# Two-layer attention and mixture-of-experts kernel: expert results scattered to token order, and one whole weight copy per tile

**Trace summary.** One profiled execution on the slowest core, in us unless ns is written; L12 is line 12 of the kernel. 1 busy time (PEld: TensorE's weight loads), 2 busy tenths in 40 slices (PEclk: granted clock), 3 DMA queues, 4 the chain that ended last, 5 costly groups with the idle time before them and its releaser, 6 DMA issues.

```text
span 2732.7 us, 64218 instructions
## 1 busy us (share of the span) xinstructions
PE 2058.7 (75%) x17604; PEld 1336.3 (49%) x17788; DVE 1719.0 (63%) x5052; ACT 1409.8 (52%) x3258; POOL 1128.9 (41%) x1397
## 2 busy tenths in 40 slices
PE   1899999898999947999179988888888882788000
PEld 0355455444555547999135544544455541677000
DVE  3777777777777524343478877877777754444444
ACT  0366666565666615777126655556555661566000
POOL 1112444343433354333533345445454325322776
PEclk9899999999999958999579999999999995899555
DMA  5232234222332032222334333433334303233222
GB/s 147 62 100 66 68 97 104 71 68 80 91 100 69 26 101 61 69 69 66 92 87 116 87 88 107 115 84 91 83 102 111 80 25 109 84 96 94 85 85 80
DMA packets 232254, 233.42 MB, mean 85 GB/s; under 512 B 31324, under 2 KB 211996, under 8 KB 223740
## 3 DMA queue, kind: packets, MB, share of 16 engines
q1 hardware_dynamic: 172608, 176.42, 24.3%
q0 software_dynamic: 17088, 35.03, 4.7%
q10 hardware_dynamic: 42300, 18.78, 2.4%
HBM read 127.76 MB, written 103.42 MB: 85 GB/s over the span
## 4 chain that ended last, share of the span: by engine, by line
PE 43%; DVE 19%; issue 13%; POOL 9%; ACT 6%; DMA 4%; ACTq 3%; SPq 1%; DVEq 1%; another core or an unknown queue 0%; POOLq 0%
PE o_ps L196 7%; DVE neg_max L493 6%; PE m_ps L218 5%; PE s_ps L1363 5%; PE m_ps L1373 5%; PE s_ps L180 5%; POOL last_got_sb L1213 4%; PE m_ps L213 4%; PE s_ps L178 3%; DMA k_stack<-stack_dram 3%; PE misc L238 2%; ACT probs L377 2%; ACTq L1410 1%; PE misc L297 1%; ACT x_hidden L1395 1%
## 5 line engine op out<-in xcount | busy, mean ns | idle before, releaser
L493 DVE TENSOR_REDUCE neg_max<-m_ps 128x1 f32<-128x384 f32 (+3 forms) x1408 | 861.9, 638 | 336.3 <-PE m_ps L218 283.3
L377 ACT ACTIVATE probs<-s_ps 128x1024 f32<-128x1024 f32 (+3 forms) x1024 | 693.5, 702 | 435.5 <-PE s_ps L180 411.6
L218 PE MATMUL m_ps<-k_stack,q_stack 128*128 128x128 bf16 (+3 forms) x1984 | 496.7, 307 | 0.0
L213 PE MATMUL m_ps<-causal_sb,ident_sb 128*128 128x128 bf16 (+2 forms) x1408 | 356.9, 253 | 173.1 <-DVE neg_max L493 106.8
L180 PE MATMUL s_ps<-q_stack,k_stack 128*128 128x384 bf16 (+3 forms) x1928 | 477.4, 299 | 0.0
L178 PE MATMUL s_ps<-ident_sb,causal_sb 128*128 128x128 bf16 x2048 | 412.9, 222 | 36.0 <-ACT probs L377 18.5
L196 PE MATMUL o_ps<-probs,v_aug 128*32 128x512 f32 (+3 forms) x4096 | 382.9, 446 | 0.6
L1200 POOL DMA_INDIRECT sorted_in<-route_rows,route_row x256 | 255.6, 998 | 174.3 <-DVE route_row L1043 107.0
L1395 ACT ACTIVATE x_hidden<-s_ps,x_tile_tail 128x128 f32<-128x128 f32 x828 | 243.7, 367 | 103.0 <-PE s_ps L1363 63.3
L213 PEld LDWEIGHTS m_ps<-causal_sb,ident_sb 128*128 128x128 bf16 x1408 | 138.8, 99 | 318.2 <-DVE neg_max L493 239.0
L1459 POOL COPY x_tile_w<-x_w 128x512 f32 (+1 forms) x278 | 151.1, 544 | 307.6 <-PE s_ps L1363 307.6
(11 more groups left out here) (205 smaller groups left out, 2829.0 us busy)
## 6 DMA issues: line engine op xcount, KB each, us to landing
q_stack<-stack_dram SPq DMA_DIRECT2D x64, 512.0 KB, 7.4
k_stack<-stack_dram SPq DMA_DIRECT2D x64, 512.0 KB, 9.1
stack_dram<-part SPq DMA_DIRECT2D x64, 384.0 KB
x_rows<-sorted_in SPq DMA_DIRECT2D x278, 64.0 KB, 1.8
sorted_out<-x_out ACTq DMA_DIRECT2D x278, 64.0 KB, 1.6
stack_dram<-part SPq DMA_DIRECT2D x64, 256.0 KB
stack_dram<-part SPq DMA_DIRECT2D x64, 128.0 KB
kept_dram<-route_shared SPq DMA_DIRECT2D x16, 256.0 KB, 2.3
```

Of the source, the lines that this page charges most:

```text
L213: mm(bank[:, :, keys - P:keys], W.ident16[:, :], W.causal[:, :].unsqueeze(1).to_broadcast([P, heads, P]), start=True, stop=False, skip_gro ...
L218: last = mm(bank[:, h - h0, :], A.q_stack[:, nxt, pair, qt * P:(qt + 1) * P], A.k_stack[:, nxt, half, pair, 0:keys], start=False, stop=(h ...
L377: do(A.probs[:, g % 4, :, 0:T - kt * P], W.s_ps[:, 2 * (g % 2):2 * (g % 2) + 2, 0:T - kt * P], ACT.Exp, scale=SCALE).then_inc(A.probs_read ...
L493: v.tensor_reduce(A.neg_max[:, ph, qt, h0:h0 + heads], W.m_ps[:, g % 2, 0:heads * (qt + 1) * P].rearrange("p (h k) -> p h k", h=heads), AX ...
```

**Starting point.**

| what | value |
|---|---|
| time, median of 3 runs | 2726.76 us (2725.78 to 2728.68) |
| the profiled execution | 2734.48 us, span 2732.7 us |
| whole span, busy | PE 75%, DVE 63%, ACT 52%, POOL 41% |
| experts of layer 0, 1050 to 1150 us | PE 100.00 of 100, ACT 76.68, DVE 39.99, POOL 36.36; granted clock 1.00 |
| 1100 to 1240 us | 74 additions of the output bias (L1441), one a tile |
| 1296 to 1420 us, into layer 1 | DVE idle 16.0 us ahead of L1236, waiting for the gathers |
| experts of layer 1, 2320 to 2420 us | PE 74.45 of 100, ACT 56.50, DVE 42.78; granted clock 0.89 |
| 2360 to 2480 us | 88 additions of the output bias (L1441) |
| last sweep, 2540 to 2640 us | PE 0, DVE 49.17 of 100, POOL 78.91 |
| last tiles' end to the end of the span | about 2533 to 2732.7 us |

**Computes.**

```python
x = x + _layernorm(_L0_attn_ref(_layernorm(x), ...))
x = x + _layernorm(_L0_ffn_ref(_layernorm(x), ...))   # silu, top 2 of 8, width 512
x = x + _layernorm(_L1_attn_ref(_layernorm(x), ...))
x = x + _layernorm(_L1_ffn_ref(_layernorm(x), ...))   # gelu, top 2 of 14, width 256
# the mixture of layer 1:
top2_p, top2_i = jax.lax.top_k(probs, 2)
w = top2_p / jnp.maximum(top2_p.sum(-1, keepdims=True), 1e-10)
hh = jax.nn.gelu(jnp.einsum('nd,edf->nef', x, w1) + b1, approximate=False)
all_out = jnp.einsum('nef,efd->ned', hh, w2) + b2
moe_out = w[:, 0:1] * all_out[n, top2_i[:, 0]] + w[:, 1:2] * all_out[n, top2_i[:, 1]]
result = jnp.clip(x + moe_out, -100.0, 100.0)
```

**Modification.** The expert results go by an indirect DMA on GpSimd straight to a buffer in token order (`token_out`). So each sorted row carries two more floats, its token and its expert's choice number, and VectorE works out a row index for each tile. The collections load both results of a batch element with one plain DMA; the eight gathers, their index copies and the table shifting (`result_rows`) are gone. GpSimd copies no w1 any more: w1, tail and the expert's number are one row of `X.weights` (1157 floats in layer 0, 643 in layer 1), copied whole by VectorE for even and by ScalarE for odd tiles. ScalarE issues no stores.

```diff
 def experts_tensor(pe, nc, R, X, W):
...
         if is_slot(R, s + 1):
             i = (k + 1) % 2
-            pe.wait_ge(X.w1_ready, c + 2)
+            pe.wait_ge(*copied(X, k + 1, i4))
             pe.wait_ge(X.turned_ready, c + 2)
...
 def experts_scalar(act, nc, R, X, W):
...
         if is_slot(R, s + 1):
-            act.wait_ge(X.tail_ready[(k + 1) % 2], X.before // 2 + i4 * 2 + (k + 1) // 2 + 1)
+            act.wait_ge(*copied(X, k + 1, i4))
             act.wait_ge(X.up_full, c + 2)
...
         if is_slot(R, s + 2) and k % 2 == 1:
             e = expert_of(act, R, s + 2)
-            act.wait_ge(*R.weights_there)
             if begun(c - 1):
                 act.wait_ge(X.out_ready, c - 1)
                 act.sem_inc(W.passed, 1)
-            nc.scalar.activation(X.tile_tail[:, (k + 2) % 4, :], X.tail[:, bass.ds(e, 1), :]
-                                 .rearrange("p a f -> p (a f)"), ACT.Copy).then_inc(X.tail_ready[k % 2], 1)
-        if is_slot(R, s - 2):
-            act.wait_ge(X.out_ready, c - 1)
-            act.sem_inc(W.passed, 1)
-            act.dma_start(W.sorted_out[bass.ds((s - 2) * P, P), :], X.out[:, (k - 2) % 4, :]
-                          ).then_inc(X.out_written[(k - 2) % 4], 16)
+            nc.scalar.activation(X.tile[:, (k + 2) % 4, :], X.weights[:, bass.ds(e, 1), :]
+                                 .rearrange("p a f -> p (a f)"), ACT.Copy).then_inc(X.copied[1], 1)
...
 def experts_vector(dve, nc, R, X, W):
...
-                v.tensor_copy(X.tile_tail[:, (k + 2) % 4, :], X.tail[:, bass.ds(e, 1), :]
-                              .rearrange("p a f -> p (a f)")).then_inc(X.tail_ready[k % 2], 1)
+                v.tensor_copy(X.tile[:, (k + 2) % 4, :], X.weights[:, bass.ds(e, 1), :]
+                              .rearrange("p a f -> p (a f)")).then_inc(X.copied[0], 1)
...
+            v.scalar_tensor_tensor(X.ids[:, b:b + 1], X.rows[:, (k - 1) % 8, C + 1:C + 2], X.tile[:, b, X.number:],
+                                   X.rows[:, (k - 1) % 8, C:C + 1], ALU.not_equal, ALU.add)
...
 def experts_gpsimd(pool, nc, R, X, W):
...
-            nc.gpsimd.tensor_copy(X.tile_w1[:, (k + 2) % 2, :], X.w1[:, bass.ds(e, 1), :]
-                                  .rearrange("p a f -> p (a f)")).then_inc(X.w1_ready, 1)
+        if is_slot(R, s - 1):
+            b = (k - 1) % 4
+            pool.wait_ge(X.out_ready, c)
+            pool.sem_inc(W.passed, 1)
+            pool.indirect_dma_start(W.token_out, bass.IndirectOffsetOnAxis(ap=X.ids[:, b:b + 1], axis=0),
+                                    X.out[:, b, :], None).then_inc(X.out_written[b], 16)
...
 def collect_load(sp, R, W, b, buf=0, bufs=1):
...
     sp.dma_start(R.kept[buf][:, :, :], W.kept[b].rearrange("(t p) c -> p t c", p=P)).then_inc(R.kept_loaded[buf], 16)
+    sp.dma_start(R.got[buf][:, :, :, :], W.token_out[bass.ds(b * (TOP * T), TOP * T), :]
+                 .rearrange("(t p j) c -> p t j c", p=P, j=TOP)).then_inc(R.got_loaded[buf], 16)
...
-def gather(pool, nc, R, W, b, turn, k, buf=0, bufs=1):
...
-def result_rows(dve, nc, R, W):
...
+def copied(X, k, i4):
+
+    return X.copied[k % 2], X.before // 2 + i4 * 2 + k // 2 + 1
```

More of the change, by code:

```diff
@@ L550, in body @@
         for slot in range(SLOTS):
-            if slot == 0 and has(n + 3) and layer == 1:
-                collect_index(dve, nc, Q, n + 3, turn)
             groups = schedule[slot] if has(n + 1) else []
@@ L698, in body @@
                 scatter(pool, nc, R, W, n - 3, cur, slot - 8)
-            if 1 <= slot <= 8 and has(n + 3) and layer == 1:
-                gather(pool, nc, Q, W, n + 3, turn, slot - 1)
             if slot == 13 and has(n + 3) and layer == 1:
@@ L754, in body @@
         if has(n - 2):
-            b, src = n - 2, R.total[:, :, :] if layer == 0 else R.rows[:, nxt, :, :]
+            b, src = n - 2, R.total[:, :, :] if layer == 0 else R.rows[:, nxt, :, 0:C]
             if layer == 1:
@@ L807 @@
 MAX_E = 14
+ROW = C + 2
 class Routing:
@@ L818, in __init__ @@
         self.layer, self.n, self.width = layer, experts, width
-        self.table_start, self.table_steps = table_steps, table_steps + 12 + 2 * (experts - 1)
+        self.table_start, self.table_steps = table_steps, table_steps + 8
         self.chunks = width // P
@@ L838, in __init__ @@
             "seen new rank hot_rank row_f row".split())
[L839 to L842, removed]
+        (self.got_stats, self.got_mean_var, self.got_rstd) = (bufs[name] for name in
+            "got_stats got_mean_var got_rstd".split())
+        (self.tiles, self.tiles_i, self.marks, self.table_f, self.table) = (bufs[name] for name in
+            "tiles tiles_i marks table_f table".split())
         (self.pad_row, self.passed, self.table_step, self.counts_full, self.tiles_ready,
@@ L847, in __init__ @@
             "marks_ready table_full table_ready pad_ready".split())
-        self.row_all, self.weight = (sb(name, [P, TILES, TOP]) for name in ("row_all", "weight"))
+        self.weight = sb("weight", [P, TILES, TOP])
         (self.place_step, self.choice_step, self.var, self.rstd_ready, self.eps_added, self.step, self.rows_ready) = (sem(name) for name in
@@ L866, in __init__ @@
                 "nt_ready mix_full sum_ready".split())
-        self.gathered = [ctx.enter_context(nc.semaphore(f"r{layer}_gathered{i}")) for i in range(layer + 1)]
+        self.got_loaded = [ctx.enter_context(nc.semaphore(f"r{layer}_got_loaded{i}")) for i in range(layer + 1)]
         self.kept_loaded = [ctx.enter_context(nc.semaphore(f"r{layer}_kept_loaded{i}")) for i in range(layer + 1)]
@@ L886, in routing_buffers @@
         got=[shared[:, 0:2 * TT, :].rearrange("p (t j) c -> p t j c", j=TOP)], kept=[shared[:, 2 * TT:3 * TT, :]],
-        rows=sb("rows", [P, NB, TT, C]), turned=sb("turned", [P, T]),
+        rows=sb("rows", [P, NB, TT, ROW]), turned=sb("turned", [P, T]),
         square_sum=sb("square_sum", [P, 2, TT]), rstd=sb("rstd", [P, 3, TT]),
@@ L945, in x_norm @@
         for t in range(TT):
-            out = R.rows[:, turn, t, :] if R.layer == 1 else R.normed[:, t, :]
+            out = R.rows[:, turn, t, 0:C] if R.layer == 1 else R.normed[:, t, :]
             last = nc.vector.tensor_scalar(out, A.x[:, b * TT + t, :], A.minus_mean[:, bass.ds(b * TT + t, 1)],
@@ L1042, in place @@
             dve.wait_ge(R.scattered, MOVES * b)
+        v.tensor_copy(R.rows[:, turn, :, C], W.token[:, bass.ds(b * TT, TT)])
+        v.tensor_copy(R.rows[:, turn, :, C + 1], R.best_f[:, :, 0])
         v.tensor_copy(R.row[:, turn, :, :], R.row_f[:, :, :]).then_inc(R.row_ready, 1)
-        v.tensor_copy(R.row_all[:, bass.ds(b * TT, TT), :], R.row_f[:, :, :]).then_inc(R.place_step, 1)
+        v.tensor_reduce(R.new[:, 0:E], R.chosen[:, :, 0:E].rearrange("p t e -> p e t"), AX.X, ALU.add).then_inc(R.place_step, 1)
         dve.wait_ge(R.place_step, step + 3)
-        v.tensor_reduce(R.new[:, 0:E], R.chosen[:, :, 0:E].rearrange("p t e -> p e t"), AX.X, ALU.add).then_inc(R.place_step, 1)
-        dve.wait_ge(R.place_step, step + 4)
         v.tensor_tensor(R.seen[:, 0:E], R.seen[:, 0:E], R.new[:, 0:E], ALU.add).then_inc(R.seen_ready, 1)
@@ L1098, in route_gpsimd_rows @@
     pool.wait_ge(R.rstd_ready, 2 * b + 2)
-    nc.gpsimd.tensor_tensor(R.rows[:, turn, :, :], R.total[:, :, :], spread(R.rstd[:, 2, :], 2, [P, TT, C]),
+    nc.gpsimd.tensor_tensor(R.rows[:, turn, :, 0:C], R.total[:, :, :], spread(R.rstd[:, 2, :], 2, [P, TT, C]),
                             ALU.mult).then_inc(R.rows_ready, 1)
@@ L1122, in route_turn_rows @@
     for t in range(TT):
-        last = nc.tensor.transpose(W.misc[:, t * P:(t + 1) * P], R.rows[:, turn, t, :], W.ident[:, :])
+        last = nc.tensor.transpose(W.misc[:, t * P:(t + 1) * P], R.rows[:, turn, t, 0:C], W.ident[:, :])
     last.then_inc(R.ft_full, 1)
@@ L1286, in sb @@
             return stack.enter_context(nc.sbuf_tensor(f"x{R.layer}_{name}", shape, dt))
[L1289 to L1294, removed]
+        self.b1, self.b2, self.number = F + R.chunks * C, F + R.chunks * (C + 1), F + R.chunks * (C + 1) + C
+        self.weights = sb("weights", [P, n, self.number + 1])
+        self.w1, self.tail = self.weights[:, :, 0:F], self.weights[:, :, F:self.number]
+        self.tile = sb("tile", [P, 4, self.number + 1])
+        self.rows = sb("rows", [P, 8, ROW])
+        self.ids = sb("ids", [P, 4], U32)
         self.rows_t = sb("rows_t", [P, 2, P])
@@ L1362, in body @@
             for f in range(R.chunks):
-                last = mm(W.s_ps[:, i, f * P:(f + 1) * P], X.tile_w1[:, i, f * P:(f + 1) * P],
+                last = mm(W.s_ps[:, i, f * P:(f + 1) * P], X.tile[:, (k + 1) % 4, f * P:(f + 1) * P],
                           X.rows_t[:, i, :], start=True, stop=True)
@@ L1367, in body @@
             i = (k - 1) % 2
-            pe.wait_ge(X.tail_ready[i], X.before // 2 + i4 * 2 + (k - 1) // 2 + 1)
+            pe.wait_ge(*copied(X, k - 1, i4))
             pe.wait_ge(X.hidden_ready, c)
@@ L1373, in body @@
```

(76 more changed lines are left out.)

92 lines of the change are left out of this document (41 added, 51 removed).

**After the run.** Change in run time: +4.4%.

The changed kernel takes 2846.14 us (median of four runs, 2845.62 to 2849.53) beside 2726.59 us before: a ratio of 1.044, 95% interval 1.0422 to 1.0458. The forecast was 2785 us, at most 2840. The span of the profiled execution grew by 115.0 us, from 2732.7 to 2847.7. It divides by stages as follows. The borders are first and last starts of lines in the two traces: first weight load of up, last addition of the output bias, first and last weight load of the score matmul.

A forecast was written before the change was run, and what follows sets the result against it. TensorE was taken to bound layer 0's experts, GpSimd's gathers the last sweep; the change takes slack out of the expert stages. +145 - 57 - 16 - 10 - 4 gives about +58: 2785 us, between 2735 and 2840, slower 0.86.

The forecast's parts named there:

- Its mechanism: Expert stages: up of an odd tile waits for ScalarE's whole copy, behind the even tile's activation, which waits for its up.
- 145 us: Both expert stages: the loss entered in the sum, about 105 us in layer 0 and 40 us more in layer 1.
- 16 us of waiting for gathers: Entry into layer 1: the waiting for gathers goes, 16 us come back.
- 10 us of table shifting: Entry into layer 1: the shifting of the table goes, about 10 us come back.
- The few us credited to the attention of layer 1: Attention of layer 1: a few us come back, entered as 4 in the sum.
- The copy's length: ScalarE's copy of 1157 floats in layer 0: an estimated 1.22 us, by the slope from 644 and 386 floats.
- +121 for +105: Experts of layer 0: two tiles take 5.3 to 5.4 us instead of 3.8, so 68 pairs lose about 105 us.
- The prediction's turn of the ring: Layer 0, two tiles: ups end at about 3.0 us, activation 1.14, copy 1.2, hops; 5.3 to 5.4 us.
- +62 for +40: Experts of layer 1: two tiles take about 3.3 us instead of 2.73, 40 us more over 71 pairs.
- -68 for -57: Last sweep: without gathers about 8 us a batch element instead of about 11.9, 57 us less in all.
- The other side: ScalarE's copy overlaps more of TensorE's down work, pairs lose only half: about 2715 us; chance of faster 0.11.

**Why the prediction was right in direction and too small.**

**The main cause.** The kernel got 119.6 us slower (115.0 in the profiled executions, to which the stages belong) because the two expert stages lost 183 us, 120.6 in layer 0 and 62.1 in layer 1, while the last sweep gained 68 by its plain loads. Of the 183 us, 168 were lost because the weight copies came too late for up, a tile's first matmuls. With the same copies on the same engines made two tiles earlier, in eight buffers instead of four, the stages took 261.3 and 210.6 us where they had taken 381.3 and 258.3, and the kernel took 2673.86 us against 2846.14, 2% less than the kernel before. With ScalarE's copies alone made earlier (one run, 2730.91 us) the stages gave back 105 us; the other 63 are VectorE's, whose wait was hidden behind ScalarE's. The split holds for that order; VectorE's copies alone were not made earlier.

**What failed.** The forecast was +58 us. Its mechanism held, and two steps of its sum failed. The time of one turn of copies, up and activation was added up with next to nothing for the handovers between engines, so the expert stages were to lose 145 us and lost 183. And two savings were credited that were not on the path: 16 us of waiting for gathers on entering layer 1 and 10 us of table shifting, where these stretches grew by 0.7 and 6.8 us. The last sweep made up for 11 us of it. The few us credited to the attention of layer 1 came, 5.6 in its score matmuls.

**The mechanism was forecast.** The prediction said that up of an odd tile would wait for ScalarE's whole copy, which stands behind the even tile's activation, which waits for the even tile's up, while TensorE has only one down and one transpose to fill the gap. The trace shows that ring, in which each step waits for the one before: 80.1 us of TensorE's idle time before up in 53 pairs of tiles of layer 0 (1100 to 1390 us), all of it ended by that copy, and 90.5 of 90.8 us in layer 1 (2450 to 2700 us). Moving the copy ahead of the activation, with nothing else changed, brought layer 0 from 381 to 304 us. Cutting it in two, so that up waits for 646 ns of copying and not 1184, brought layer 0 to 344 us (one run), as 68 pairs times the 0.54 us saved would have it.

**The copy's length was right.** An estimate of 1.22 us from the copies of 644 and 386 floats stood against 1.18 us measured. The Trainium skill, "ScalarE: Activation LUTs", section "What ACT_TABLE_LOAD costs", gives 186 ns and 0.833 ns an element for an activation with immediate scale and bias; by that the estimate is 1150 ns for 1157 floats, and the trace has 1184.

**Layer 0 was 16 us short (+121 for +105).** The prediction's turn of the ring was 5.3 to 5.4 us for two tiles; in the trace it is 5.53 on the average, which over 68 turns is 12 of the 16 us. In one turn of 5.64 us, 0.22 and 0.27 us pass between the copy's end and the start of up, where the sum left at most 0.1 us for all hops. And the even tile's activation starts 3.17 us after the odd tile's up began, not 3.0: after its wait up takes 1.15 us and not 1.06, and the next up begins 2.00 us after it and not 1.9.

**Layer 1 was 22 us short (+62 for +40).** Here a turn is 258.3 us / 71 = 3.64 us, and 3.3 were forecast. The terms that the prediction writes down, 0.6, 0.65, 0.76 and 0.3, add up to 2.3 us; 3.3 needs another 1.0 us from the odd tile's up to the even tile's, which is not written there and took 1.13 us in one turn of the trace. In that turn the even tile's up took 0.68 us and not 0.6, and there was no term for the 0.12 us from its end to the activation and the 0.23 us from the copy's end to the next up. The premise that GpSimd's w1 copies had run ahead does not hold throughout layer 1: before the change 25.1 us of TensorE's idle time before the weight loads of up ended with them (2360 to 2480 us).

**Two gains were not there (33 us).** First, 16 us were to come back on entering layer 1, as VectorE had waited so long for gathers. But only the wait of one engine was read, and not what the new load would stand behind: it is issued by SyncE behind the setting up of the layer, so the first collection begins 6 us later after the experts than before, and the second one makes up for it; the sum is +0.7 us. Second, 10 us were to come from the table shifting that is gone. VectorE had finished it 13 us before GpSimd's padding, for which the row loads wait. It was never on the path; the stretch grew by 6.8 us, of which 2.6 us pass on GpSimd from the start of the new fill of padding rows to the first padding DMA, and the rest wasn't traced to its causes.

**The last sweep gave more than forecast (-68 for -57).** The root on GpSimd and VectorE's chain set 7.5 us a batch element, where 8 were forecast, and the first collection begins 9.6 us after the last tile's addition, where it had begun 14.6 us after it. The prediction's own numbers, 11.9 and 8 us over 16 batch elements, give 62 us and not 57.

**The other side.** The prediction's way to a faster kernel was that ScalarE's copy would overlap more of TensorE's work. It can't in that order of the program: the copy is issued after an activation that needs the up just before it. With the copy made two tiles earlier it does: between 1100 and 1200 us TensorE was busy for 100 of 100 us, ScalarE for 85.

**Rivals.** The scatter on GpSimd is not the cause: with plain stores in its place layer 0 took 381.1 us, the same, and with the copies made early it ran beside a TensorE that was busy for 100 of 100 us. Nor is the work of copying whole rows of weights, which the same run does in full. In layer 1 the run with plain stores decides nothing, as its stores held up the row loads; but with the scatter in place and the copies made early layer 1 took 210.6 us against 196.2 before, so with the copies in time the scatter can be behind no more than these 14 us. What makes them was not tried. In that run's trace TensorE waits 9.5 us for row loads between 2370 and 2500 us, where the kernel before shows no such wait between 2360 and 2480 us.

**What to carry to other kernels.**

Before a copy is merged or moved, write down which later instruction waits for it and what stands before it on its new engine; a copy that is cheap and whose engine is idle 40% of the time can still set the pace, if it is issued after something that depends on the consumer's last step. Where no engine is full and the clock stays, look for a ring, and try to break it by depth (more buffers, an earlier tile) before making the work less. When one wait is removed, read the trace again for the wait behind it; and credit a saved wait only after finding what the new operation will stand behind on its own queue.

**What the runs showed of the hardware that was not expected.**

TensorE's clock stayed granted in full (1.00) with the engine idle for 27 of 100 us, in gaps of 1.5 us. A [128, 1] operation of VectorE that writes one index a partition (L1421) takes 220 ns. VectorE stood idle 0.52 us on the average before its weight copies in layer 0 (27.4 us before 53 copies), where the program has it load the expert's number. GpSimd's indirect DMA took 1.17 us on the average in layer 0: in the timeline from 1199 to 1208 us 0.96 us for the two that did not run beside one of VectorE's weight copies, 1.26 and 1.45 us for the two that did. Why was not tried.
